# Shift placements issued by ScalarE, three output buffers, and new instruction orders in a vision tower on eight cores

## The edit

`place_shifts` moves from SyncE's list to ScalarE's, with the same wait, source and target. `res` has three buffers and three semaphores for its stores. The lists of all engines are laid out anew: the same steps in another order, with other PSUM banks, and TensorE's bare waits moved with them. Of the lists, the diff below shows the heads and, for SyncE, the ends.

```diff
 
 XT = 3
+RB = 3
 X_EARLY = 3
 TB = 3
...
         ptt = sb("ptt", [P, TB, NK, P], BF16)
-        res = sb("res", [P, 2, E], F32)
+        res = sb("res", [P, RB, E], F32)
 
 
...
 
-            def place_shifts(s):
-
-                sp.wait_ge(S["sh_read"], s + 1)
-                kind, n = SLOTS[s]
-                if kind == "global":
-                    dst = gqs[SR:QR, :, 0:GC]
-                else:
-                    dst = qs[SR:QR, :, n % GI * TOK:(n % GI + 1) * TOK]
-                sp.dma_start(dst, mt[:, s % 2, :]).then_inc(S[f"shift{s % 2}"], 16)
-
...
-                sp.dma_start(o_dram[t * P:t * P + n, :], res[0:n, t % 2, :]).then_inc(S[f"out{t % 2}"], 16)
+                sp.dma_start(o_dram[t * P:t * P + n, :], res[0:n, t % RB, :]).then_inc(S[f"out{t % RB}"], 16)
...
             load_tok(1)
             load_x(0)
+            load_bias_tok()
             load_tok(2)
-            load_bias_tok()
             load_x(1)
             load_x(2)
             load_x(3)
             load_x(4)
             load_x(5)
             load_x(6)
+            load_x(7)
             load_weight(0)
-            load_x(7)
             load_qkv()
             load_comp()
             load_weight(1)
             load_x(8)
...
             spread_part(15, False)
-            spread_part(15, True)
-            spread_part(14, True)
-            place_shifts(16)
-            place_shifts(17)
             turn_prod(12)
             turn_prod(13)
-            place_shifts(18)
+            store(10)
+            turn_prod(14)
+            turn_prod(15)
             store(11)
             store(12)
-            place_shifts(19)
-            turn_prod(14)
-            turn_prod(15)
             turn_prod(16)
             turn_prod(17)
             store(13)
             store(14)
             store(15)
-            store(16)
             turn_prod(18)
             turn_prod(19)
+            store(16)
             store(17)
             turn_prod(20)
             turn_prod(21)
+            turn_prod(22)
+            turn_prod(23)
             store(18)
-            turn_prod(22)
             store(19)
             store(20)
-            turn_prod(23)
             turn_prod(24)
             store(21)
             store(22)
             store(23)
             store(24)
-            sp.wait_ge(S["out0"], 16 * ((NT + 1) // 2))
-            sp.wait_ge(S["out1"], 16 * (NT // 2))
+            sp.wait_ge(S["out0"], 16 * ((NT + 2) // 3))
+            sp.wait_ge(S["out1"], 16 * ((NT + 1) // 3))
+            sp.wait_ge(S["out2"], 16 * ((NT + 0) // 3))
 
 
         @block.tensor
...
 
+            def place_shifts(s):
+
+                act.wait_ge(S["sh_read"], s + 1)
+                kind, n = SLOTS[s]
+                if kind == "global":
+                    dst = gqs[SR:QR, :, 0:GC]
+                else:
+                    dst = qs[SR:QR, :, n % GI * TOK:(n % GI + 1) * TOK]
+                act.dma_start(dst, mt[:, s % 2, :]).then_inc(S[f"shift{s % 2}"], 16)
+
...
-                free(act, S[f"out{t % 2}"], 16 * (t // 2))
+                free(act, S[f"out{t % RB}"], 16 * (t // RB))
                 n = tile_rows(t)
-                act.activation(res[0:n, t % 2, :], bank[b][0:n, 0:E], ACT.Copy, scale=pq[0:n, t % 4, 5:6]
+                act.activation(res[0:n, t % RB, :], bank[b][0:n, 0:E], ACT.Copy, scale=pq[0:n, t % 4, 5:6]
                                ).then_inc(S["dn_read"], 1)
...
             w_high(0)
+            x_high(0)
             w_high(1)
-            x_high(0)
             w_high(2)
             x_high(1)
             x_high(2)
             x_high(3)
             x_high(4)
+            x_high(5)
             normalise1(0)
-            x_high(5)
             normalise1(1)
             x_high(6)
-            keep_ln1t(0, 5)
-            keep_ln1t(1, 6)
+            x_high(7)
+            keep_ln1t(0, 6)
+            keep_ln1t(1, 7)
             normalise1(2)
             normalise1(3)
-            keep_ln1t(2, 0)
-            keep_ln1t(3, 1)
-            x_high(7)
+            keep_ln1t(2, 1)
+            keep_ln1t(3, 2)
             high_part(0, 3)
-            high_part(1, 5)
+            high_part(1, 4)
             normalise1(4)
             normalise1(5)
-            x_high(8)
             keep_ln1t(4, 7)
             normalise1(6)
-            keep_ln1t(5, 2)
-            keep_ln1t(6, 3)
...
-                pool.tensor_tensor(res[0:n, t % 2, :], res[0:n, t % 2, :], h[0:n, t % NH, :], ALU.add
+                pool.tensor_tensor(res[0:n, t % RB, :], res[0:n, t % RB, :], h[0:n, t % NH, :], ALU.add
                                    ).then_inc(S["res_ready"], 1)
 
```

ScalarE's list now holds, for the first slots:

```diff
...
             keep_ln1t(9, 0)
+            place_shifts(0)
             high_part(3, 2)
...
             exp(0, 5, 4)
+            place_shifts(1)
+            place_shifts(2)
             x_high(14)
...
             exp(2, 4, 4)
+            place_shifts(3)
             exp(2, 5, 6)
...
             high_global(1, 4)
+            place_shifts(4)
             exp(3, 0, 1)
```

More of the change, by code:

```diff
@@ L947, in _ @@
-            pe.wait_ge(S["exp_ready"], 2)
-            turn_shifts(1, 1)
[L949 to L955, removed]
+            turn_ln1(10, 7)
+            pe.wait_ge(S["exp_ready"], 3)
+            compress(2, 4)
+            embed_low(13, 2)
+            pe.wait_ge(S["s_read"], 13)
+            turn_shifts(1, 1)
@@ new lines, in _ @@
+            turn_shifts(3, 2)
+            pe.wait_ge(S["exp_ready"], 12)
+            scores_t(2, 5, 6)
+            pe.wait_ge(S["exp_ready"], 13)
+            score(4, 3, 0)
+            pe.wait_ge(S["exp_ready"], 14)
+            score(4, 4, 1)
+            pe.wait_ge(S["sh_read"], 4)
+            weigh(1, 0, 2)
+            pe.wait_ge(S["exp_ready"], 15)
+            score(4, 5, 4)
+            pe.wait_ge(S["ao_ready"], 1)
+            turn_ln1(12, 3)
+            weigh(1, 1, 2)
+            pe.wait_ge(S["s_read"], 24)
@@ new lines, in _ @@
+            weigh(2, 0, 0)
+            pe.wait_ge(S["exp_ready"], 16)
+            turn_ln1(13, 6)
+            weigh(2, 1, 0)
+            pe.wait_ge(S["s_read"], 25)
+            turn_heads(0, 1)
+            pe.wait_ge(S["ot_ready"], 2)
+            turn_out(1, 2)
+            pe.wait_ge(S["ln1t_ready"], 12)
+            compress(3, 7)
+            turn_out(2, 3)
+            turn_heads(1, 0)
+            pe.wait_ge(S["aot_ready"], 1)
+            scores_t(3, 0, 1)
+            scores_t(3, 1, 2)
@@ new lines, in _ @@
+            pe.wait_ge(S["zt_ready"], 2)
+            scores_t(5, 3, 7)
+            pe.wait_ge(S["pr_ready"], 4)
+            scores_t(5, 4, 2)
+            pe.wait_ge(S["pr_ready"], 5)
+            scores_t(5, 5, 6)
+            pe.wait_ge(S["exp_ready"], 29)
+            score(7, 3, 3)
+            pe.wait_ge(S["pr_ready"], 6)
+            score(7, 4, 0)
+            pe.wait_ge(S["exp_ready"], 30)
+            score(7, 5, 5)
+            pe.wait_ge(S["exp_ready"], 31)
+            pe.wait_ge(S["sh_read"], 7)
@@ new lines, in _ @@
+            pe.wait_ge(S["prod_ready"], 1)
+            up(1, 1, 7, 1)
+            pe.wait_ge(S["zt_ready"], 3)
+            scores_t(6, 0, 6)
+            pe.wait_ge(S["sh_read"], 8)
+            scores_t(6, 1, 4)
+            pe.wait_ge(S["sg_ready"], 3)
+            scores_t(6, 2, 3)
+            pe.wait_ge(S["ot_ready"], 6)
+            score(8, 0, 5)
+            pe.wait_ge(S["prod_ready"], 2)
+            score(8, 1, 2)
+            pe.wait_ge(S["prod_ready"], 3)
+            score(8, 2, 0)
@@ L1260, in _ @@
+            pe.wait_ge(S["zt_ready"], 5)
+            scores_t(8, 5, 5)
+            pe.wait_ge(S["pr_ready"], 8)
+            scores_t(9, 0, 0)
+            pe.wait_ge(S["h_ready"], 16)
+            scores_t(9, 1, 6)
+            pe.wait_ge(S["pr_ready"], 9)
+            scores_t(9, 2, 2)
             pe.wait_ge(S["exp_ready"], 48)
-            scores_t(9, 1, 0)
+            down(2, 1)
             pe.wait_ge(S["exp_ready"], 49)
-            pe.wait_ge(S["pr_ready"], 8)
-            up(4, 0, 3, 6)
+            scores_t(9, 3, 3)
@@ L1276, in _ @@
+            up(4, 1, 6, 1)
+            weigh(8, 1, 0)
             pe.wait_ge(S["exp_ready"], 53)
[L1277 to L1278 removed]
+            turn_ln1(14, 2)
+            pe.wait_ge(S["exp_ready"], 54)
+            turn_ln1(15, 3)
+            pe.wait_ge(S["h_ready"], 17)
             pe.wait_ge(S["sg_ready"], 9)
[L1280 removed]
+            up(5, 0, 7, 4)
             pe.wait_ge(S["sg_ready"], 10)
[L1282 removed]
+            scores_t(9, 4, 6)
@@ new lines, in _ @@
+            turn_z(6, 6)
+            project_out(11, 5)
+            pe.wait_ge(S["h_ready"], 19)
+            turn_z(7, 1)
+            pe.wait_ge(S["dn_read"], 6)
+            turn_ln1(17, 7)
+            pe.wait_ge(S["pr_ready"], 10)
+            score(10, 0, 3)
+            pe.wait_ge(S["pr_ready"], 11)
+            score(10, 1, 4)
+            pe.wait_ge(S["ln1t_ready"], 17)
+            pe.wait_ge(S["pr_ready"], 12)
```

(274 more changed lines are left out.)

2558 lines of the change are left out of this document (1130 added, 1428 removed).

## The computation

```python
h = patches @ W.T + b                              # 128 images x 196 tokens, 768 -> 256
y = layernorm(h)
local  = causal_attn(y[..., :128] @ w_lqkv + b)    # 8 heads of 16, over 196 tokens
c      = (y.reshape(B, 49, 4*256) @ w_comp + b)[..., 128:]
glob   = repeat(causal_attn(c @ w_gqkv + b), 4)    # 8 heads of 16, over 49
local, glob = local @ w_lproj + b, glob @ w_gproj + b
g = softmax(concat(local, glob) @ w_gate + b)
h = h + concat(g0 * local, g1 * glob)
z = act_quant(layernorm(h))                        # per row, 127 / max|z|
p = silu(z @ quant(w_gate).T) * (z @ quant(w_up).T)  # 256 -> 1024, weights -1, 0, 1
out = h + act_quant(p) @ quant(w_down).T           # 1024 -> 256
```

## Where the time went without the edit

| what | value |
|---|---|
| time, median of 3 runs | 353.54 us (353.43 to 368.31) |
| the profiled execution's own time | 354.96 us |
| its span on the slowest core (core 5) | 353.2 us; the cores lie between 345.6 and 353.2 us |
| TensorE busy, matmuls | 317.9 us (90%) |
| VectorE, ScalarE, GpSimd busy | 267.1, 242.8, 203.2 us (76, 69, 58%) |
| DMA | 37.55 MB, mean 106 GB/s |

### One profiled run, no edit

The page is one execution under the profiler, slowest core; times in us unless marked ns, Lnnn a source line. Parts: engine busy times, 40 slices in busy tenths (PEclk is TensorE's granted clock), DMA queues, the critical chain, the costliest instruction groups (busy, mean ns, idle before and its releaser), DMA issues. The chain is left out here.

```text
span 353.2 us, 9494 instructions; the slowest of 8 cores (345.6 to 353.2 us)
## 1 busy us (share of the span) xinstructions
PE 317.9 (90%) x3248; PEld 248.6 (70%) x3248; DVE 267.1 (76%) x732; ACT 242.8 (69%) x502; POOL 203.2 (58%) x427
## 2 busy tenths in 40 slices
PE   0799699999999899999989998999999999769664
PEld 0798698888878577878966876889766766634233
DVE  1479657987388899848598797825889997889790
ACT  2356433337737899998579995456679999748672
POOL 7137849957176632378959597633865021678223
PEclk9999969999999999999999999999999999869898
DMA  7995973653535332238823399634245213402353
GB/s 140 268 330 187 166 246 71 145 84 105 126 74 117 72 74 35 60 90 149 169 63 63 85 171 124 62 72 101 53 90 71 46 49 61 92 0 59 77 125 76
DMA packets 57457, 37.55 MB, mean 106 GB/s; under 512 B 37074, under 2 KB 53442, under 8 KB 57026
## 3 DMA queue, kind: packets, MB, share of 16 engines
q1 hardware_dynamic: 57410, 36.95, 49.4%
HBM read 15.02 MB, written 3.21 MB: 52 GB/s over the span
## 5 line engine op out<-in xcount | busy, mean ns | idle before, releaser
L2642 DVE TENSOR_REDUCE nmax<-bank 68x2 f32<-68x392 f32 (+2 forms) x104 | 57.2, 591 | 7.1 <-PE bank L708 3.2
L827 PE MATMUL bank<-w_up,zt 128*128 128x512 bf16 (+1 forms) x200 | 52.6, 403 | 2.7 <-ACT zt L2047 1.3
L1991 ACT ACTIVATE pt<-bank 128x392 f32<-128x392 f32 (+2 forms) x112 | 45.8, 479 | 11.6 <-PE bank L743 7.7
L604 PE MATMUL bank<-w_hi,x_hi 128*128 128x256 f32 (+1 forms) x150 | 40.5, 305 | 10.8 <-ACT x_hi L1901 10.8
L2515 DVE TENSOR_TENSOR prod<-bank,sg 128x512 f32<-128x512 f32 (+1 forms) x50 | 32.7, 683 | 10.8 <-ACT sg L2058 10.8
L607 PE MATMUL bank<-w_lo,x_hi 128*128 128x256 f32 (+1 forms) x150 | 38.4, 291 | 0.0
L604 PEld LDWEIGHTS bank<-w_hi,x_hi 128*128 128x128 f32 (+1 forms) x150 | 29.6, 197 | 11.4 <-ACT x_hi L1901 11.1
L827 PEld LDWEIGHTS bank<-w_up,zt 128*128 128x128 bf16 (+1 forms) x200 | 18.8, 102 | 25.3 <-issue 8.5
L3374 POOL TENSOR_TENSOR x_lo<-xt,x_hi 128x768 fp32r<-128x768 f32 (+1 forms) x18 | 32.0, 1785 | 6.5 <-ACT x_hi L1901 5.3
L2058 ACT ACTIVATE sg<-bank,au 128x512 f32<-128x512 f32 (+1 forms) x50 | 32.9, 689 | 3.5 <-PE bank L827 3.0
L3402 POOL TENSOR_TENSOR res<-res,h 128x256 f32<-128x256 f32 (+1 forms) x25 | 18.3, 736 | 29.0 <-ACT res L2077 28.8
(11 more groups left out here) (176 smaller groups left out, 912.4 us busy)
## 6 DMA issues: line engine op xcount, KB each, us to landing
xt<-in_x SPq DMA_DIRECT2D x21, 384.0 KB, 4.7
qs<-part SPq DMA_DIRECT2D x48, 98.0 KB, 3.7
ks<-part SPq DMA_DIRECT2D x48, 98.0 KB, 3.8
out<-res SPq DMA_DIRECT2D x24, 128.0 KB, 1.9
gqs<-gpart SPq DMA_DIRECT2D x24, 49.0 KB, 2.4
gks<-gpart SPq DMA_DIRECT2D x24, 49.0 KB, 2.3
prod<-in_ffn_gate SPq DMA_DIRECT2D x1, 1024.0 KB, 10.9
pr_room<-in_ffn_up SPq DMA_DIRECT2D x1, 1024.0 KB, 14.0
```

The source lines that it names most:

```text
L604: mm(o, x_hi[:, t % XB, k, 0:n], w_hi[:, k, :], start=(k == 0), stop=False)
L827: m = mm(bank[b][0:n, :], zt[:, t % 2, k, 0:n], w_up[:, k, c:c + HALF], start=(k == 0), stop=(k == 1))
L1991: act.activation(dst, src, ACT.Exp, scale=HD ** -0.5).then_inc(S["exp_ready"], 1)
L2642: dve.tensor_reduce(o, i, AX_X, ALU.max, negate=True).then_inc(S["s_read"], 1)
```

## On the chip

New time over old: 0.9885, so faster.

| | before | after |
|---|---|---|
| ratio to the kernel before | 1 | 0.9885, 95% interval 0.9858 to 0.9912 |
| time | 353.5 us (353.43 and 353.54) | 349.32 us median of 4 (349.0 to 350.08) |
| the profiled execution's own time | 354.96 us | 349.37 us |
| spans of the eight cores in it | 345.6 to 353.2, mean 349.3 us | 344.2 to 347.6, mean 345.9 us |

Runs in which one die shows a lower granted clock (368.31 and 370.29 us for the kernel before) are left out everywhere but in the medians given for the experiments.

A forecast was written before the change was run, and what follows sets the result against it. TensorE was taken to bound the kernel between its ends, busy 317.9 of 353.2 us. From 353.5 us, start -1, placements +1, third buffer -1 and denser tail -1.5 gave 351.0 us, expected between 345.5 and 357.0.

The forecast's parts named there:

- the start: Head of the kernel: new orders shorten TensorE's 10.8 us wait for the split x; -1 us.
- The 250 us between the ends: Middle of the kernel: TensorE idles less than 6 us there, so new orders can give back little while it stays fed.
- ScalarE's placements: ScalarE's list: 20 placements of 748 ns, 15 us if held as long, little of it visible; +1 us.
- the forecast's way to the other side: Full stretches: ScalarE, held at placements, delays exponentials feeding TensorE; half of 15 us shows, 361 us; slower by over 2%: 0.09.
- The third buffer: Near the end: extra buffer of the scaled down projection removes ScalarE's 2.2 us wait for stores; about -1 us.
- The denser tail: Tail: products and copies closer together, which also raises the granted clock from 0.80 and 0.88; -1.5 us.

## Afterwards

### Where the prediction held, and where it failed

The direction and the range held: 351.0 us was forecast and 349.3 us measured. The sum was too small, 2.5 us where 4.1 us came, and it was as near as it is by luck: of its four terms the start was several times too small, and the other three can't be found in the runs.

**Main cause.** The new orders brought the gain. With the placements put back on SyncE and the new orders and three buffers kept, the kernel took 350.8 us (ratio 0.992, interval 0.988 to 0.996), with the same step times from 126 to 299 us and a mean of the cores of 345.7 us against 345.9 us in the changed kernel and 349.2 us in the kernel before; with the placements on ScalarE, three buffers and the old orders it took 362.7 us (1.023). The first part of the gain is at the head. After the same 148 matmuls TensorE stands at 31.5 us before and 31.9 us after, after the same 282 at 52.8 and 48.6 us. With one swap there in the old orders, the mean of the cores fell by 2.1 us over ten runs. The new orders spend half of this lead by the 1156th matmul (1.9 us left at 122 us), win 3.0 us more between the 1511th and the 2424th (153 to 241 us), and end 3.4 us ahead on the mean of the cores.

What the third buffer is worth to the new orders wasn't isolated, as their lists can't run on two: ScalarE scales tile 20 ahead of the products of tiles 22 and 23, while SyncE stores tile 18, whose buffer tile 20 would need, behind their transposes. It isn't needed for a gain of this size: the old orders with neighbouring steps exchanged at four places, two buffers and SyncE placing took 350.8 us, 0.986 of the kernel before.

**The failing step: the start was put at 1 us, and for the wrong reason.** The forecast gave it 1 us because the split of tile 0 now comes ahead of the second weight split, so that TensorE waits less for the first split x. That wait is 9.4 us instead of 10.8 on the slowest cores, but on the mean the first matmul began only 0.2 us earlier and the 148th ended no earlier. What came instead is 4.7 us between the 148th and the 282nd matmul, which took 16.7 us instead of 21.3. The row of 25 to 50 us of the kernel before had it: 3.1 us of idle time at a clock of 0.86, on which the forecast put nothing. TensorE stood for 2.1 us at 39 to 41 us, for a norm factor stuck behind GpSimd's low parts, and ran at a clock of 0.50 behind it, from 42.8 to 48.0 us on core 5. The idle time fell by 2.7 us, and the same 134 matmuls were busy for 2.0 us less. Part of the lead is spent by a new wait of 1.4 us at 53 to 55 us on core 4, for tile 9 that GpSimd normalises, with a clock of 0.83 between 50 and 60 us.

**The 250 us between the ends, which hold less than 6 us of idle time and so were to give back little.** On balance this held: from the 282nd to the 2863rd matmul the kernel before took 226.9 us and the changed one 227.3. But it isn't a stretch where nothing happens. Between the 1511th and the 2424th the new orders gained 3.0 us, of which 2.2 us was idle time (2.5 to 0.3 us on the cores with whole records) and 0.8 us busy time; they lost 2.3 us between the 282nd and the 1156th and 1.4 us between the 2528th and the 2863rd. Which waits made up the 3.0 us is only partly settled: of three single stalls that swaps in the old orders aimed at, one went for good (0.8 us, the spread of the keys ahead of a transpose in SyncE's list), one moved to the next step and one didn't move.

**ScalarE's placements, put at +1 us.** The size of one was right, 728 to 748 ns. On the mean of the cores the 20 last 15.3 us in the changed kernel, and ScalarE is idle for 9.0 us of that; on core 4 it also waited 11.0 us in 5 waits for VectorE's copy (the longest group 4.6 us in 2). In the new orders this cost nothing that the step times show; in the old ones, with the third buffer, the kernel became 2.3% slower, which is the forecast's way to the other side. The Trainium skill, "DMA: Bandwidth & Descriptors", section "Issuing engines are not separate DMA queues", says that issuing from several engines only saves the sequencer's time to initiate a DMA. The runs agree as far as SyncE's gain goes: in the new orders with SyncE placing its queue waited (core 4 of each) 41.3 us for the copies and 42.7 us for the products to transpose, with ScalarE placing 73.9 us for the products, and the mean of the cores was the same.

**The third buffer, put at 1 us.** The two waits for stores (2.2 us) are gone, and the end is no nearer: last copy to end 62.4 us with three buffers, 62.0 us before, and 62.3 us with two in the old orders with four swaps. In the changed kernel the chain that ended last ran on through the down projection itself.

**The denser tail, put at 1.5 us.** It didn't come: TensorE's clock in the last 50 us is 0.75 and 0.82, lower than the 0.80 and 0.88 of before, and the last 385 matmuls and what follows them took 70.0 us instead of 69.6.

**Not foreseen: the slowest core.** The time is that of the slowest of eight. In the two profiled executions 2.2 of the 5.6 us between the slowest spans is a narrower spread of the cores. The new orders by themselves don't bring that: with SyncE placing the slowest core stood 3.3 us above the mean over nine runs (the kernel before there 2.9 us over 22, the changed kernel 1.8 us over its four). Whether the chip, chance or ScalarE's placing made the difference stays open.

### What to carry to other kernels

Compare two orders of the same work where both have done the same work. Here that shows 4.7 us gained in a stretch of 21 us at the head, half of it lost, and 3.0 us gained later. A mark such as "the first copy of the shifts" is reached with 321 matmuls in one order and 341 in the other and puts the gain in the wrong place, and so does a count of matmuls in a fixed window, because they are of mixed sizes. A new layout of all lists can be worth no more than a few swaps at single waits (0.986 with four, against 0.9885 here). A DMA issued from a compute engine leaves that engine idle for part of the issue (here for 0.45 to 0.53 of 0.76 us), so it needs an order made for it (20 of them with the old orders and a third buffer: 2.3% slower).

### What the runs showed of the hardware

- A short starvation of TensorE costs more than itself. Behind idle gaps of 2.06 and 0.73 us the granted clock was 0.50, that is 1.2 GHz, from 42.76 to 48.00 us, and 16 products of 128x98 took 3.71 us instead of 2.00; without the gap of 2.06 us, the one of 0.73 us still there, they took 2.00 us. In the Trainium skill, "TensorE: Matmul & The Clock Gate", section "What's actually happening", activity releases a throttle between 1.2 and 2.4 GHz; the trace agrees with that.
- GpSimd's addition of one column took 1.17 us instead of 0.19 (38.13 to 39.30 us on core 5), ending as a VectorE operation of 1.49 us did (37.76 to 39.25 us), whose row in the kernel before is:

```profile
37.76 1.49 DVE L2519 TENSOR_SCALAR p<-prod 128x2048 int16<-128x2048 f32 x1
```

  In the Trainium skill, "SBUF — State Buffer", section "SBUF: two separate sides", the two share a port pair, which a GpSimd operation, or a VectorE operation in one of its two-port modes, holds for a whole instruction. The times of the two agree with that, though no row shows in which mode VectorE's ran: GpSimd's addition ended when VectorE was through, 1 us late, and that lengthened the chain that TensorE's wait at 39 us hung on.
- Behind the start the lists run without drift: with the one swap at the head, all turns of shifts from 74 to 284 us (times before) came 2.8 us earlier on the mean of the cores.
- A DMA of 24 partitions x 392 bytes issued from ScalarE takes 0.76 us of its list on the mean of 160 issues, of which ScalarE is idle for 0.45 us in the new orders and 0.53 us in the old ones.
